# Expert attention: softmax sums and negative maxima turned by transposes in place of fp32 products

**Profile.** How to read it: one execution, slowest core, us unless ns; L and a number is a source line. 1 busy time by engine, 2 the same in 40 slices (tenths; PEclk the granted TensorE clock), 3 DMA queues, 4 the chain that set the end, 5 groups by cost and what they waited for, 6 DMA issues and landing times.

```text
span 1109.7 us, 15297 instructions
## 1 busy us (share of the span) xinstructions
PE 941.4 (85%) x5062; PEld 743.9 (67%) x5062; DVE 758.0 (68%) x2113; ACT 490.5 (44%) x1060; POOL 336.9 (30%) x358
## 2 busy tenths in 40 slices
PE   2738764737889999999999996979999989999997
PEld 1526532525679999866667665769999966667665
DVE  5576749576868998866467615768989866637633
ACT  2426573426534555543434334625555543343331
POOL 1525550325556666500000001226666510000000
PEclk9968876868979999989999997989999989999999
DMA  6000000000000000042123220000000023223221
GB/s 213 1 0 1 1 1 1 1 0 1 0 1 1 1 1 1 1 128 83 69 88 97 76 68 10 1 1 1 1 1 1 1 79 107 78 77 133 88 84 51
DMA packets 27438, 43.06 MB, mean 39 GB/s; under 512 B 5088, under 2 KB 9184, under 8 KB 27104
## 3 DMA queue, kind: packets, MB, share of 16 engines
q1 hardware_dynamic: 27360, 42.09, 11.9%
HBM read 39.45 MB, written 2.62 MB: 38 GB/s over the span
## 4 chain that ended last, share of the span: by engine, by line
PE 72%; DVE 13%; issue 7%; ACT 5%; DMA 1%; POOL 1%; SPq 0%; DVEq 0%; ACTq 0%
PE PS L740 22%; PE PS L858 11%; PE PS L831 11%; PE PS L795 3%; PE PS L819 3%; PE PS L820 3%; PE PS L635 2%; PE PS L722 2%; PE PS L665 2%; PE PS L586 1%; DVE xn L1361 1%; PE PS L591 1%; PE PS L840 1%; PE PS L650 1%; DVE acc L1606 1%
## 5 line engine op out<-in xcount | busy, mean ns | idle before, releaser
L1132 ACT ACTIVATE prod<-PS,gate_s 128x192 f32<-128x192 f32 x384 | 140.5, 418 | 124.9 <-PE PS L740 120.4
L1606 DVE SCALAR_TENSOR_TENSOR acc<-PS,gate_s,acc 128x192 f32<-128x192 f32 x512 | 187.8, 405 | 7.2 <-PE PS L740 5.5
L740 PE MATMUL PS<-wqkv_h,xt_h 128*128 128x384 f32 x512 | 181.4, 354 | 2.0 <-ACT prod L1132 1.9
L740 PE MATMUL PS<-wqkv_h,xt_l 128*128 128x384 f32 x512 | 174.1, 340 | 0.0
L740 PE MATMUL PS<-wqkv_l,xt_h 128*128 128x384 f32 x512 | 174.0, 340 | 0.0
L1173 ACT ACTIVATE p_t<-PS 128x512 f32<-128x512 f32 (+3 forms) x160 | 83.7, 531 | 186.1 <-PE PS L822 116.3
L858 PEld LDWEIGHTS PS<-late,mx_s 128*128 128x128 f32 x1024 | 132.6, 196 | 36.0 <-issue 29.5
L858 PE MATMUL PS<-late,mx_s 128*128 128x128 f32 x1024 | 138.8, 282 | 7.7 <-DVE X L1682 6.4
L831 PE MATMUL PS<-p_t,qkv 128*65 128x512 f32 (+3 forms) x320 | 143.1, 533 | 0.0
L1642 DVE TENSOR_REDUCE row_max<-PS 128x1 f32<-128x512 f32 (+3 forms) x160 | 93.8, 608 | 58.2 <-PE PS L795 42.6
L740 PEld LDWEIGHTS PS<-wqkv_h,xt_h 128*128 128x128 f32 x512 | 97.3, 190 | 11.7 <-DVE acc L1606 3.7
(11 more groups left out here) (241 smaller groups left out, 1683.6 us busy)
## 6 DMA issues: line engine op xcount, KB each, us to landing
mx_s<-spread SPq DMA_DIRECT2D x256, 128.0 KB, 2.9
out_dram<-X SPq DMA_DIRECT2D x8, 256.0 KB, 2.3
raw<-wqkv_dram SPq DMA_DIRECT2D x1, 1536.0 KB, 6.8
late<-late_dram SPq DMA_DIRECT2D x1, 1024.5 KB, 8.8
early<-early_dram SPq DMA_DIRECT2D x1, 745.5 KB, 4.2
spread<-rw_t SPq DMA_DIRECT2D x16, 32.0 KB, 1.6
raw<-split_dram SPq DMA_DIRECT2D x1, 384.0 KB, 7.7
w_gx<-w_in_dram SPq DMA_DIRECT2D x8, 1.0 KB, 2.5
```

Of the source, the lines that this page charges most:

```text
L740: last = nc.tensor.matmul(bank(4 + g % RING)[:, 0:2 * QKV], x_part[:, par, tok], w_part[:, cols], start=(m == 0), stop=(m == 2))
L1132: nc.scalar.activation(prod[:, t % 2, 2 * m + h, :], bank(4 + g % RING)[:, h * QKV:(h + 1) * QKV], ACT.Copy, scale=gate_s[:, par, t, e:e + ...
L1606: last = v.scalar_tensor_tensor(acc[:, q, h, :], y, weight, acc[:, q, h, :], ALU.mult, ALU.add)
```

**Timings so far.**

| what | before |
|---|---|
| median of three runs | 1110.51 us |
| the profiled execution's own time | 1111.58 us |
| its span in the trace | 1109.7 us |
| TensorE busy | 941.4 us (85%) |
| weight loads busy | 743.9 us (67%) |
| VectorE busy | 758.0 us (68%) |
| ScalarE busy | 490.5 us (44%) |
| TensorE's share of the chain that ended last | 72% |

**Task.**

```python
rw = _gating(hidden_states, sim_matrix, gates)          # 16 experts per token
q = einsum('bte,bted->btd', rw, einsum('btc,ecd->bted', hidden_states, q_proj))
...                                                     # k and v likewise, head size 64
scores = einsum('bqd,bkd->bqk', q, k) * scale
scores = where(causal, scores, -inf)
attn = einsum('bqk,bkd->bqd', softmax(scores), v)
mixed = attn[:, :, None, :] * rw[..., None]
return einsum('bted,edc->btc', mixed, o_proj)
```

**Change tried.** The product of the negative maxima with the identity becomes a transpose instruction against the same identity. The four products of the sums with a one become four transposes against the 1x1 corner of the identity at partition 64, whose value is also one. In the assumed costs "sum" and "rw" go from 0.9 to 0.45.

```diff
-PE_COST = {"prep": 0.9, "low": 0.0, "max": 0.23, "nm": 0.22, "st": 0.46, "pv": 0.86, "sum": 0.9, "rw": 0.9, "bc": 0.0, "og": 0.87}
+PE_COST = {"prep": 0.9, "low": 0.0, "max": 0.23, "nm": 0.22, "st": 0.46, "pv": 0.86, "sum": 0.45, "rw": 0.45, "bc": 0.0, "og": 0.87}
...
-                    nc.tensor.matmul(bank(shared_bank(("nm", c, n)))[0:CT, 0:P], neg_max[:, c % 2, :], ident[:, :], start=True, stop=True).then_inc(sem("nmt_done", s), 1)
+                    nc.tensor.transpose(bank(shared_bank(("nm", c, n)))[0:CT, 0:P], neg_max[:, c % 2, :], ident[:, :]).then_inc(sem("nmt_done", s), 1)
...
-                        last = nc.tensor.matmul(bank(shared_bank(("sum", c, n)))[:, t:t + 1], sum_s[HD:HD + 1, c % 2, t * P:(t + 1) * P],
-                                                ones[HD:HD + 1, 0:1], start=True, stop=True)
+                        last = nc.tensor.transpose(bank(shared_bank(("sum", c, n)))[:, t:t + 1], sum_s[HD:HD + 1, c % 2, t * P:(t + 1) * P],
+                                                   ident[HD:HD + 1, HD:HD + 1])
```

**Forecast.** The prediction took TensorE to bound the two expert attentions. Savings of 7.8 us (sums) and 1.7 us (maxima), together 9.5, less about 1.5 for reordering, took 1110.5 to 1102.5 us, 8 in 10 between 1098.5 and 1107.

**After the run.** Faster: a run takes 1.6% less time than it did.

The changed kernel takes 1092.59 us in the median of four runs (1092.29 to 1093.63), beside 1110.15 us before (1109.12 to 1111.07). The ratio is 0.9843, with a 95% interval of 0.9829 to 0.9857: about 17.5 us less, where 8.0 us were forecast. The profiled execution's span went from 1109.7 to 1091.7 us.

The account below looks back on a forecast made before the run.

Parts of the forecast that it names:

- That TensorE sets the pace: Expert attentions: TensorE, busy 29.10 and 29.07 of 30 us, so its savings shorten the stage nearly one for one.
- That half of the matmuls go: Sums and negative maxima: one matmul per transpose in place of two, 128 to 64 and 32 to 16.
- That a matmul keeps its price: Sums: 0.122 us per matmul, 0.49 saved per event, 7.8 us; negative maxima: 0.11 per event, 1.7 us.
- That the reordering costs about 1.5 us: Static order of output products: lowered costs swap a few neighbours, some swaps end in waits, about 1.5 us lost.
- The way to the other side: Each of 16 chunks: a swap makes TensorE wait 0.8 us, costing 12.8 us, ending at 1114 us; slower chance 0.05.

**Why the prediction was wrong in size.**

The main cause of the gain is what was forecast, fp32 products replaced by transposes in a stream that TensorE limits. With the order of the change in both kernels, and unused matmuls in both that kept the clock up behind an idle time, the transposes alone made 13.97 us of difference (1105.11 to 1091.14 us). The forecast of 1102.5 us, with a lower bound of 1098.5, was too slow; 1092.59 us was measured. The failed step is the price of a transpose, taken as that of the matmul that it replaces: 9.5 us in the sum, 13.6 by the traces. The profiled spans shrank by 18.0 us, 10.0 more than the 8.0 forecast: 4.1 of it is this price; about 4 is the reordering, put at a loss of 1.5 us where the traces show a gain of about 2.5; about 2 lies in pieces where the granted clock was below its upper level.

**That TensorE sets the pace.** Right. In the inner stretches of both attentions TensorE was busy for 148.75 of 153.80 us before and for 142.78 of 147.48 after, at the full granted clock; its busy time fell by 5.97 us there and the length by 6.32.

**That half of the matmuls go.** Right: 128 became 64 for the sums, 32 became 16 for the maxima.

**That a matmul keeps its price.** This step failed. I took 0.122 us for each matmul of the sums, from eight in 0.98 us, and halved the count, which gave 0.49 us per event. Four transposes take 0.33 us, 0.083 each, so an event saves 0.65. The weight load of one row of 128 fell from a median of 187 to 136 ns. For the maxima I took off an estimated 0.11 us, for which I named no row, and 0.20 went (0.31 to 0.11). Together 13.6 us stand where the prediction has 9.5. The two prices fit as a sum: with the transposes put in and the order left as it was, TensorE's busy time over six chunk changes fell by 5.14 us, and six times 0.85 is 5.1. One by one they are rough: the sums alone took 3.33 us of busy time there, the maxima alone 2.16, which is 0.56 and 0.36 per event. The trace of before had a transpose to price by: the kernel already turned its gate weights this way, four of them from 636.38 to 636.74 us in TensorE's timeline,

```profile
636.38 0.60 PE L849 MATMUL PS<-early,gate 128*16 128x128 f32 x4
636.74 0.48 PE L819 MATMUL PS<-q_two,k_two 128*128 128x512 f32 x1
```

0.36 us for four, or 0.09 each, though each streams 128 columns. I used that group for its count and not for its price. With 0.36 in place of 0.49 the sums alone would have come to 16 x 0.62 = 9.9 us.

In the Trainium skill, "TensorE: Matmul & The Clock Gate", section Terms, the transpose mode is called four times faster for fp32. This case's trace agrees with the direction: 0.98 to 0.33 us is a factor of 3.0, 0.31 to 0.11 a factor of 2.8, for turns this small.

**That the reordering costs about 1.5 us.** Wrong in sign, as far as the traces show. With the lowered costs alone six chunk changes took 152.35 us in place of 153.80 in the first attention and 151.71 in place of 152.99 in the second, 2.7 us less. In the changed kernel the pieces at the full clock shrank by 15.7 us, 2.5 more than the 13.2 that the turns in them are priced at, which fits. I had also said that the first six output products of a chunk move about 6% later and a few neighbours swap; in the list the first stays, the next five move by 1 to 4% of the assumed time since the chunk's start, and 45 pairs of TensorE's events change places in each attention. More of the order's worth shows with the transposes: without the reordering they shortened the same stretch of the first attention by only 3.89 us of the 5.14 that left TensorE's busy time, because the output products then waited 1.9 us for VectorE's weighted gates (0.9 before); with it that wait was 0.5 us and the whole stretch fell by 6.32. This is read from waits and not from a run that moves these products alone. In the time of the whole kernel the reordering alone gave nothing (ratio 0.9998, 0.9988 to 1.0008), though the profiled execution with it had a span 3.1 us shorter than that of the kernel before; where the gain goes in the other runs is not shown.

**The clock, of which the prediction had nothing.** TensorE idles 3.22 us at the end of each attention, in every kernel without the unused matmuls, and in 11 of 12 such cases the granted clock was low just behind it (0.56 over the first 2 us in the first attention of the kernel before, most of that time at the lower level of 1.2 GHz). The 48 output matmuls there took 14.08 us in both attentions together before, 12.94 in the changed kernel, and 16.06 with the lowered costs alone, for the same work. With matmuls put into the idle time, the clock stayed at its upper level in both kernels that had them, and the difference made by the transposes fell from 16.8 us (1109.41 to 1092.59, runs of different series) to 13.97. In the first chunk change of these two kernels the clock still differed (0.85 and 1.00 in the first attention).

So of the 18.0 us between the two profiled spans, 15.7 lie in pieces that ran at the full clock before and after: 12.60 in the six chunk changes of both attentions, 1.83 in the last chunks and 1.29 in their sums. Another 1.14 us is the clock behind the idle time. The first chunk change, in which the clock was below its upper level too (0.59 before and 0.70 after in the second attention), holds 1.45, where the two turned maxima in it are priced at 0.4; most of the rest may be the clock, but that wasn't isolated.

**The way to the other side**, a wait of 0.8 us in each of 16 chunks, did not come in the changed kernel. A smaller form of it, 1 us more waiting for the gates per attention, did come in the kernel with the transposes and the old order.

What stays open: how the 13.6 us divide between sums and maxima; why the clock didn't fall behind the idle time in the second attention of the changed kernel's profiled execution, and whether it does so in its other runs, of which there is no trace.

**What to carry to other kernels.**

A small turn between partitions and columns, written as an fp32 product with an identity or a one, ran as two matmuls here; as a transpose it ran as one, and each of the short ones was also cheaper (0.083 against 0.122 us). Price an operation by the nearest one of its own kind in the trace, from its first start to the next instruction's, and not by a fraction of the one that it replaces; a single such interval is still a rough price. When the engine that sets the pace gets faster, try moving its consumers of other engines' work later in a static order; here that is read from waits. Compare variants over stretches at the same granted clock: the same 48 matmuls took from 5.53 to 8.37 us.

**What the runs showed of the hardware.**

Thirteen matmuls of about 0.23 us with no use, put into 3.22 us of idle time, made a kernel faster: 4.3 us by the medians, 5.9 by the ratios to the kernel before of each series. In the changed kernel it was 1.45 and 2.6 us, which is not clear of noise. Of the twelve such idle times in the six kernels without them (two in each), eleven were followed by 48 matmuls that took 6.93 to 8.37 us, and one by 48 that took 5.53, at a granted clock of 1.00; how long it stayed low differed from kernel to kernel.

The gain of the parts was not their sum. The lowered costs alone gave 0.2 us and the transposes alone 9.0 us by the runs' ratios, both together 17.4. At the full clock, in the six chunk changes of the first attention, it is 1.45 and 3.89 against 6.32: 1 us of the excess per attention is waits that the order takes away, and much of the rest, by the traces, is where the clock fell: the 48 matmuls at both ends took 2.0 us more with the lowered costs alone, 1.25 more with the transposes alone and 1.14 less with both.
